# Tile 3's first state by two 16-bit planes instead of fp32 transposes in a gated graph network

**Profile.** How to read it: one execution, slowest core, us unless ns; L and a number is a source line. 1 busy time by engine, 2 the same in 40 slices (tenths; PEclk the granted TensorE clock), 3 DMA queues, 4 the chain that set the end, 5 groups by cost and what they waited for, 6 DMA issues and landing times.

```text
span 367.7 us, 6595 instructions
## 1 busy us (share of the span) xinstructions
PE 359.4 (98%) x2141; PEld 183.3 (50%) x2141; DVE 321.6 (87%) x587; ACT 299.6 (81%) x505; POOL 270.9 (74%) x270
## 2 busy tenths in 40 slices
PE   8999999999999999999999999999999999999993
PEld 4555554555555555555545555555545555555551
DVE  3988989898989899999999999998988987777786
ACT  5988998989879989798877979899887776777773
POOL 3587789878686879878656987878765787655696
PEclk9999999999999999999999999999999999999998
DMA  7635357587654486766832666474763434388322
GB/s 240 219 58 82 71 124 126 114 169 137 158 87 104 113 167 154 154 144 127 173 89 69 146 136 152 85 173 87 156 162 87 114 86 88 57 200 183 67 69 86
DMA packets 108721, 46.04 MB, mean 125 GB/s; under 512 B 97808, under 2 KB 98448, under 8 KB 108688
## 3 DMA queue, kind: packets, MB, share of 16 engines
q1 hardware_dynamic: 108544, 45.50, 56.5%
q10 hardware_dynamic: 144, 0.13, 0.1%
HBM read 17.57 MB, written 4.19 MB: 59 GB/s over the span
## 4 chain that ended last, share of the span: by engine, by line
PE 90%; DVE 3%; POOL 2%; ACT 2%; DMA 1%; issue 1%; DVEq 0%; POOLq 0%; ACTq 0%
PE ps_r L331 9%; PE ps_z L333 9%; PE ps_z L331 9%; PE ps_r L332 9%; PE ps_z L332 9%; PE ps_r L333 9%; PE ps_s L417 5%; PE ps_s L418 5%; PE ps_hn L333 4%; PE ps_in L333 4%; PE ps_hn L331 4%; PE ps_in L332 4%; PE ps_hn L332 4%; PE ps_in L331 4%; PE ps_in L449 2%; DMA nat<-hp 1%
## 5 line engine op out<-in xcount | busy, mean ns | idle before, releaser
L913 POOL TENSOR_TENSOR zh<-z,h 128x512 f32<-128x512 f32 x80 | 101.6, 1270 | 71.7 <-ACT z L553 71.2
L547 ACT ACTIVATE r<-ps_r,b_sum,unscale 128x512 f32<-128x512 f32 x80 | 62.2, 777 | 38.6 <-PE ps_r L333 38.1
L918 POOL TENSOR_TENSOR hp<-h,hp 128x512 f16<-128x512 f32 x64 | 74.1, 1157 | 0.6 <-ACT hp L568 0.5
L562 ACT ACTIVATE ps_in<-ps_in,b_ih,unscale 128x512 f32<-128x512 f32 x79 | 59.3, 751 | 18.2 <-DVE ps_in L706 17.1
L700 DVE SCALAR_TENSOR_TENSOR rhn<-ps_hn,b_hn,r 128x512 f32<-128x512 f32 x80 | 59.8, 748 | 10.2 <-ACT r L547 9.7
L706 DVE TENSOR_TENSOR ps_in<-ps_in,rhn 128x512 f32<-128x512 f32 x80 | 56.0, 700 | 11.6 <-PE ps_in L333 6.3
L717 DVE TENSOR_TENSOR h<-zh,ps_in 128x512 f32<-128x512 f32 x78 | 53.7, 688 | 9.1 <-POOL zh L913 1.1
L553 ACT ACTIVATE z<-ps_z,b_sum,unscale 128x512 f32<-128x512 f32 x80 | 61.6, 769 | 0.0
L712 DVE SCALAR_TENSOR_TENSOR ps_in<-z,ps_in 128x512 f32<-128x512 f32 x78 | 54.0, 692 | 6.6 <-ACT ps_in L562 6.6
L694 DVE TENSOR_TENSOR s_lo<-ps_s,s_hi 128x512 f16<-128x512 f32 x80 | 54.5, 681 | 0.3 <-ACT s_hi L541 0.3
L541 ACT CAST s_hi<-ps_s 128x512 f16<-128x512 f32 x80 | 46.6, 582 | 0.3 <-PE ps_s L418 0.3
(11 more groups left out here) (145 smaller groups left out, 755.1 us busy)
## 6 DMA issues: line engine op xcount, KB each, us to landing
x_in<-in_x SPq DMA_DIRECT2D x16, 256.0 KB, 3.7
adj_in<-in_adj SPq DMA_DIRECT2D x16, 256.0 KB, 4.1
x_out<-in_xT SPq DMA_DIRECT2D x16, 256.0 KB, 3.2
mask_in<-in_mask_row SPq DMA_DIRECT2D x16, 256.0 KB, 4.1
out<-x_out SPq DMA_DIRECT2D x15, 256.0 KB, 2.4
nat<-hp SPq DMA_TRANSPOSE x64, 3.1
fold_in<-in_fold_lhs SPq DMA_DIRECT2D x1, 320.0 KB, 3.8
hp<-nat SPq DMA_TRANSPOSE x17, 3.3
```

What stands on the lines that cost most here:

```text
L547: nc.scalar.activation(r[:], ps_r[:], ACT.Sigmoid, bias=b_sum[:, 0:1], scale=unscale[:, 0:1]).then_inc(r_done, 1)
L562: nc.scalar.activation(ps_in[K % 2][:], ps_in[K % 2][:], ACT.Tanh, bias=b_ih[:, 2:3], scale=unscale[:, 0:1]).then_inc(n_done, 1)
L913: nc.gpsimd.tensor_tensor(zh[:, K % 2], z[:, K % 2], h[:, t % RING], ALU.mult).then_inc(zh_done, 1)
L918: nc.gpsimd.tensor_tensor(h_lo(t), h[:, t % RING], h_hi(t), ALU.subtract).then_inc(h_lo_done, 1)
```

**Starting point.**

| | us |
|---|---|
| median of 3 runs | 368.96 (368.83 to 369.42) |
| profiled execution, its own time | 369.71 |
| span of the profiled execution | 367.7 |
| TensorE matmuls busy | 359.4 (98%) |
| VectorE busy | 321.6 (87%) |
| ScalarE busy | 299.6 (81%) |
| GpSimd busy | 270.9 (74%) |

**Computes.**

```python
h = jnp.maximum(_layernorm(x, axis=-1), 0.0)      # x: 64 graphs x 128 nodes x 128 channels, fp32
A = (adj != 0).astype(x.dtype)
for l in range(5):                                # five layers with one GRU cell
    m = jnp.einsum('bnd,de->bne', h, weight[l])
    agg = jnp.einsum('bij,bid->bjd', A, m)
    h = _gru_cell(agg, h, w_ih, w_hh, b_ih, b_hh) # gates r, z, n of 128 channels
return x + h * nodemask[..., None]
```

**Patch.** Tile 3 joins tiles 4 to 15 in the way of the two planes. GpSimd makes its split in unit 0, ahead of the low part of `nat`; the DMA of the planes goes right behind the transpose of tile 3's pair; VectorE joins both halves in unit 2, after unit 3's `s_lo` and before unit 2's new state. TensorE's transposes of tile 3 in unit 2, and ScalarE's copy from `ps_t`, fall away. The numbering of the planes' buffers starts from tile 3.

```diff
+PLANES = 3
             def transpose_halves(t):
-                sp.wait_ge(split_done, 2 * (t - FIRST + 1))
-                if t - FIRST >= 2:
+                sp.wait_ge(split_done, 2 * (t - PLANES + 1))
+                if t - PLANES >= 2:
                     sp.wait_ge(h_init, t - 1)
...
                     transpose_first(t)
+                if t >= PLANES:
+                    transpose_halves(t)
...
-                if K + 1 < FIRST:
+                if K + 1 < PLANES:
                     transpose_first(K + 1)
                 aggregate(K + 1)
...
-                if K < FIRST - 1:
+                if K < PLANES - 1:
                     transposed(K + 1)
...
                 if K == 0:
                     copy_chunk(0)
+                if K == PLANES - 1:
+                    join(PLANES, 0)
+                    join(PLANES, 1)
                 if K == 1:
                     new_state(0)
...
+            def split(t, half):
+
+                pool.wait_ge(h0_done, 2 * t + 1 + half)
+                columns = slice(half * TILE // 2, (half + 1) * TILE // 2)
+                nc.gpsimd.tensor_copy(halves[:, t % 2, :, columns], h0[:, t % LN, columns].bitcast(U16).rearrange(
+                    "p (c b) -> p b c", b=2)).then_inc(split_done, 1)
...
                 if K == 0:
+                    split(PLANES, 0)
+                    split(PLANES, 1)
                     natural_low(3)
                     late_high(0)
```

More of the change, by code:

```diff
@@ L507, in layernorm @@
                     act.wait_ge(nat_lo_init, t - LN + 1)
-                    act.wait_ge(t_mm, min(t - LN + 1, FIRST))
+                    act.wait_ge(t_mm, min(t - LN + 1, PLANES))
                 for q in (2 * half, 2 * half + 1):
@@ L532, in split @@
                 act.wait_ge(h0_done, 2 * t + 1 + half)
-                if t - FIRST >= 2:
-                    act.wait_ge(halves_loaded[t % 2], 16 * ((t - FIRST) // 2))
+                if t - PLANES >= 2:
+                    act.wait_ge(halves_loaded[t % 2], 16 * ((t - PLANES) // 2))
                 nc.scalar.copy(halves[:, t % 2, :, half * TILE // 2:(half + 1) * TILE // 2],
@@ L757, in join @@
             def join(t, half):
-                dve.wait_ge(halves_loaded[t % 2], 16 * ((t - FIRST) // 2 + 1))
+                dve.wait_ge(halves_loaded[t % 2], 16 * ((t - PLANES) // 2 + 1))
                 if t >= RING:
```

**Outcome.** The edit hardly moved the run time (+0.37%).

| | before | after |
|---|---|---|
| median, runs made side by side, us | 369.50 (8 runs) | 370.77 (8 runs) |
| ratio, 95% interval | | 1.0037 (1.0023 to 1.0051) |
| profiled execution, us | 369.71 | 371.07 |
| span of the profiled execution, us | 367.7 | 369.3 |
| TensorE matmuls busy, us | 359.4 | 360.0 |

The kernel is slower by 0.37%, which is 369.5 x 0.0037 = 1.37 us (0.85 to 1.88 us). The forecast was a ratio of 1.0015 (0.57 us) and a most likely time of 369.5 us; the runs of the kernel before, taken again beside the change, lie 0.5 us above those that the forecast started from, so ratios are compared here; 370.77 us also lies above the range given, 368.8 to 370.3 us. The eight runs of the change spread from 370.21 to 371.51 us, those of the kernel before from 368.83 to 370.39 us.

A forecast was written before the change was run, and what follows sets the result against it. TensorE was taken as the busiest engine (359.4 of 367.7 us), VectorE close behind. The sum was 0.43 us gained and given back and 0.57 us lost: 369.5 us, range 368.8 to 370.3.

The forecast's parts named there:

- The gain is given back at once: TensorE, units 2 to 4: the 0.43 us gained by dropping tile 3's transposes is lost waiting for unit 4's transposed state.
- The stall by the joins: Unit 4: two joins (1.45 us) on VectorE move s_lo by 1.03 us, so TensorE stalls 0.57 us.
- GpSimd's two splits into the 16-bit planes: On GpSimd, estimated 0.6 us each: they fit before the state's low half, which waited 0.53 us for ScalarE.
- strongest way to a slower kernel: Splits cost 1.16 us each, unit 4's aggregation comes some 0.7 us later, both joins take the median: 370.2 us.
- VectorE has caught up and TensorE stays late: After unit 4's stall of 0.57 us: VectorE is no longer behind, and TensorE stays late.

**Why the prediction was wrong.**

The main cause of the loss is VectorE's two joins of tile 3, and they cost twice: 0.54 us by their duration, in unit 4, and 0.53 us by being two instructions more in VectorE's program, in units 27 and 53 to 55. With the joins taken out and ScalarE's copy put back, the planes and their DMA still made, the kernel took 369.17 us against 369.11 us before (1.0003, 0.9993 to 1.0013); with the joins it took 370.26 us, again against 369.11 us (1.0037). Times over several units are taken from the start of one unit's r gate on ScalarE to that of another. The two parts, read so from the traces, add up to 1.07 us of the 1.37 us measured (interval 0.85 to 1.88 us).

- **The gain is given back at once: right, but in two waits and not one.** The prediction said that the 0.43 us of TensorE's four transposes would end in the wait for unit 4's state, which comes by DMA. The weight load of unit 4's aggregation waited 0.28 us before and 0.47 us after, and went 0.06 us later. Over half of the gain had ended earlier, which the prediction did not say: the weight load of unit 3's r product waited 0.48 us for `s_lo`, the low half of the aggregate that VectorE makes (no wait before), and unit 3's r gate, counted from unit 2's, came only 0.17 us sooner. With the transposes removed and nothing put in their place, units 2 to 10 took 34.32 us instead of 34.36 us, so 0.04 us was kept.
- **The stall by the joins: right as a mechanism, and its size in part by luck.** The prediction took 1.45 us for two joins, less 0.42 us of VectorE's idle time, and so a stall of 0.57 us of TensorE, which waits with unit 4's r product for its `s_lo`. The joins took 1.69 us, 0.24 us more, but `s_lo` started only 0.97 us later (32.94 to 33.91 us): 0.72 us of them, not 0.42 us, went into idle time and overlapping starts, among it 0.18 us of idle time ahead of VectorE's addition at 32.33 us that the prediction left out. The two errors nearly cancel, and units 2 to 10 took 0.54 us longer. A join is slow when it begins while GpSimd is in an elementwise instruction: of the 24 joins of the kernel before, 23 began so, took 0.80 to 1.48 us, and ended 0.30 to 0.33 us after the end of that instruction; the other, begun with GpSimd idle, took 0.45 us. The first join of tile 3 began at 29.47 us, within GpSimd's subtraction (29.35 us, 1.15 us long), and by those joins ended at about 30.81 us (estimate); the second followed it, and the two together ended at 31.16 us. The Trainium skill, "SBUF — State Buffer", section "SBUF: two separate sides", has it that VectorE, in a two-port mode, and GpSimd share a pair of ports under an exclusive lock: who starts first holds it for the whole instruction, and the other is blocked. The trace agrees in the ends of these joins (0.30 to 0.33 us behind GpSimd's); that a join runs in such a mode it does not show.
- **GpSimd's two splits into the 16-bit planes: right.** They were taken as 0.6 us each and took 0.612 us in the median, and the state's DMA was issued at 27.96 us instead of 27.91 us. The prediction's strongest way to a slower kernel, splits of 1.16 us each, did not happen.
- **"VectorE has caught up and TensorE stays late", and nothing more: this step failed.** The sum ended at unit 4 and took the rest of the program to run as before; anything behind unit 4 was put at nothing without a reason. The runs showed that with two more instructions VectorE pauses 0.35 us at two places of its program, and that TensorE loses 0.25 us at unit 27 and 0.27 us in units 53 to 55 behind them; at unit 27 its weight load waits 0.56 us for `s_lo`, 0.21 us in the kernel before. With two memsets of 0.06 us added to the kernel before, and no join, both pauses stood at the same instructions, units 26 to 55 took 126.15 us instead of 125.63 us, and the kernel was 0.12% slower (0.03 to 0.20%). With this term the sum would have been 0.57 + 0.53 = 1.10 us, inside the measured interval.

What stays open is what the pause is. Between the two paused instructions the trace of the change, and that with the two memsets, counts 184 instructions of VectorE; the program has 72 more there that only wait for a semaphore, which the profile does not count, so the second pause stands exactly 256 places behind the first. The Trainium skill, "Advanced Engine Details and Errata", section "ISA Cache", gives an engine's instruction cache lines of 16 KB, 256 instructions each, and only two of them. The two pauses stand one such line apart. The traces show instruction packets on two DMA queues (17 of 16 KB on one), but no run here ties one of them to VectorE's pause.

What stays open too is the part of the difference between 1.07 us and 1.37 us that is more than uncertainty. Executions of the change differ by more than that before the joins: unit 2's r gate started at 26.60 us in its first trace and at 25.96 us in its second. The wait for a DMA in units 11 and 12 was 0.5 us longer in the first trace of the change and as before in its second (units 10 to 13: 14.13 and 13.61 us, before 13.63 us); the four traces with fewer TensorE instructions have 13.61 to 14.13 us there and the four with all of them 13.10 to 13.63 us, which hints at a small cost of the shorter TensorE program and does not show it, one trace being too little against such a spread. The times leave it open as well: the joins with TensorE's transposes put back cost 0.19% (0.07 to 0.31%), and with four matmuls of zeros in their place 0.17% (0.06 to 0.29%), less than the 0.37% of the change, with intervals that overlap; the shorter TensorE program without the joins cost 0.03% (-0.07 to 0.13%) with the planes made and 0.14% (-0.02 to 0.29%) without them.

**What to carry to other kernels.**

When an engine is loaded to a few tenths of a microsecond of slack per unit, the price of work moved onto it is not only its duration in the unit where it stands: compare the two traces unit by unit to the end, and look for steps in units that the change never touched. Adding instructions of next to no length in the same place (two memsets of 0.06 us here) tells such a shift of the program from the work itself. Removing work from the busiest engine gains next to nothing where its next wait, for a transfer that other engines release, is already due within the time removed: of 0.43 us taken off TensorE here, 0.04 us was kept.

**What was not expected of the hardware.**

VectorE paused 0.35 us between two dependent instructions at two fixed places in its program, 256 instructions apart, the same in five traces of four kernels whose VectorE program is two instructions longer (units 26 to 55: 126.15 to 126.17 us) and in none of the three traces with the program of the old length (125.63 to 125.65 us); two memsets of 0.06 us were enough to bring it about. The DMA transpose of unit 11's state, a kind that takes 3.1 us in the median, took between 4.11 and 4.63 us in executions of the same kernel.
